# A frame encoder whose steps are laid out in another phase, with two slots' products on GpSimd

## The edit

The order of the items and of each engine's work within a step is another. VectorE begins a step with the value products of sequence s and makes the scores of s + 1 behind the output of s - 1; the last layer's scores and values (`last_scores`, `last_values`) lie elsewhere. TensorE does all of `second` behind the embedding item, and `residual` right behind OT. ScalarE scales queries, keys and values of s + 2 and takes KV0 and KV1 at the end of its step, behind a new semaphore `last_done`. `inv` has two buffers. GpSimd makes the products of slots 8 and 9, for scores and for values; VectorE makes those of slots 0 to 7 and all sums.

```diff
-        var, root, inv = (sb(n, [NT, 3, K]) for n in ("var", "root", "inv"))
+        var, root, inv = sb("var", [NT, 3, K]), sb("root", [NT, 3, K]), sb("inv", [NT, 2, 3, K])
...
-        SLOTS = range(-2, NB + 2)
-        STATS = range(-1, NB + 2)
+        SLOTS = range(-3, NB + 2)
+        STATS = range(-3, NB + 1)
+        stat = lambda s: START + s + 4
         is_seq = lambda f: 0 <= f < NB
         half = lambda par: slice(64 * par, 64 * par + 64)
         cols = lambda j: slice(j * NT, (j + 1) * NT)
-        STEPS = (("HT", -2), ("KV0", -2), ("KV1", -2), ("XT", -1), ("Q0", 1), ("H0", -1), ("H1", -1), ("H2", -1), ("Q1", 1),
-                 ("Q2", 1), ("E", 2), ("OT", 0))
+        STEPS = (("H0", -1), ("H1", -1), ("H2", -1), ("E", 3), ("OT", 0), ("HT", -1), ("Q0", 2), ("Q1", 2), ("XT", 0), ("Q2", 2),
+                 ("KV0", -1), ("KV1", -1))
+        inverse = lambda n, f: inv[:, (f - 3, f, f + 1)[n] % 2, n, :]
...
-        def query_products(q, u):
+        def query_products(eng, q, u):
 
             to = prod[:, first_pair(q) * D:first_pair(q + 1) * D].rearrange("p (k f) -> p k f", f=D)
-            return nc.vector.tensor_tensor(to, qk[:, u, 0:q + 1, D:2 * D], bc(qk[:, u, q, 0:D], q + 1, 1), ALU.mult)
-
-        def value_products(q, u):
+            return eng.tensor_tensor(to, qk[:, u, 0:q + 1, D:2 * D], bc(qk[:, u, q, 0:D], q + 1, 1), ALU.mult)
+
+        def value_products(eng, q, u):
 
             to = prod[:, first_pair(q) * D:first_pair(q + 1) * D].rearrange("p (h f k) -> p h f k", h=NH, f=HD)
-            return nc.vector.tensor_tensor(to, v[:, u, :, 0:q + 1].rearrange("p (h f) k -> p h f k", h=NH),
+            return eng.tensor_tensor(to, v[:, u, :, 0:q + 1].rearrange("p (h f) k -> p h f k", h=NH),
                                      bc(e[:, q, :, 0:q + 1], HD, 2), ALU.mult)
...
+            for f in range(NB):
+                u = f % 2
+                pool.wait_ge(products_made, START + f + 1)
+                for q in ON_POOL:
+                    ins = query_products(nc.gpsimd, q, u)
+                ins.then_inc(pool_scores, 1)
+                pool.wait_ge(values_open, START + f + 1)
+                for q in ON_POOL:
+                    ins = value_products(nc.gpsimd, q, u)
+                ins.then_inc(pool_values, 1)
...
                     if is_seq(s + ahead):
                         item(what, s + ahead)
-                    if is_seq(s - 1):
-                        if what == "H2":
-                            second(s - 1, range(8), (0,))
-                        elif what == "Q1":
-                            second(s - 1, range(8), (1,))
-                        elif what == "Q2":
-                            second(s - 1, (8, 9), (0, 1))
-                if is_seq(s):
-                    residual(s)
+                    if what == "E" and is_seq(s - 1):
+                        second(s - 1, range(8), (0,))
+                        second(s - 1, range(8), (1,))
+                        second(s - 1, (8, 9), (0, 1))
+                    if what == "OT" and is_seq(s):
+                        residual(s)
...
-                    i, u = int(what[1]), f % 2
+                    i, u, by = int(what[1]), f % 2, inverse(0, f)
+                    act.wait_ge(inverted, stat(f - 3))
...
                     slots = (0, 8) if what == "KV0" else (8, 10)
+                    act.wait_ge(last_done, START + f)
...
             for s in SLOTS:
+                steps(s, ("H0", "H1", "H2", "E", "OT"))
                 if is_seq(s - 1):
-                    square_residual(s - 1)
+                    square_output(s - 1)
+                if is_seq(s):
+                    square_residual(s)
                 if s in STATS:
+                    act.wait_ge(inverted, stat(s - 1))
                     nc.scalar.copy(root[0:1, 0, 0:1], core.eps[0:1, 0:1]).then_inc(squared, 1)
-                steps(s, ("HT",))
+                steps(s, ("HT", "Q0"))
                 if s in STATS:
-                    act.wait_ge(summed, START + s + 2)
+                    act.wait_ge(summed, stat(s))
                     nc.scalar.activation(root[:, :, :], var[:, :, :], ACT.Sqrt, bias=core.eps[0:NT, 0:1], scale=1.0 / D).then_inc(
                         rooted, 1)
-                    act.wait_ge(inverted, START + s + 2)
-                steps(s, ("KV0", "KV1", "XT"))
-                if is_seq(s):
-                    act.wait_ge(centered, START + s + 1)
-                    nc.scalar.activation(e[:, :, :, :], e[:, :, :, :], ACT.Exp, scale=float(HD) ** -0.5).then_inc(exp_done, 1)
-                steps(s, ("Q0",))
+                steps(s, ("Q1",))
                 if is_seq(s - 2):
                     act.wait_ge(centered2, START + s - 1)
                     nc.scalar.activation(s2[:, :, 0:K], s2[:, :, 0:K], ACT.Exp, scale=float(HD) ** -0.5).then_inc(exp2_done, 1)
-                steps(s, ("H0", "H1", "H2", "Q1", "Q2", "E", "OT"))
-                if is_seq(s - 1):
-                    square_output(s - 1)
+                if is_seq(s + 1):
+                    act.wait_ge(centered, START + s + 2)
+                    nc.scalar.activation(e[:, :, :, :], e[:, :, :, :], ACT.Exp, scale=float(HD) ** -0.5).then_inc(exp_done, 1)
+                steps(s, ("XT", "Q2", "KV0", "KV1"))
...
             def score_products(f):
                 dve.wait_ge(biased, START + f + 1)
                 for q in range(K):
-                    ins = query_products(q, f % 2)
+                    if q not in ON_POOL:
+                        ins = query_products(nc.vector, q, f % 2)
                 ins.then_inc(products_made, 1)
 
             def spreads(s):
-                dve.wait_ge(squared, START + s + 2)
+                dve.wait_ge(squared, stat(s))
                 nc.vector.tensor_reduce(var[:, :, :], sq[:, :, :, :], AX, ALU.add).then_inc(summed, 1)
 
             def invert(s):
-                dve.wait_ge(rooted, START + s + 2)
-                nc.vector.reciprocal(inv[:, :, :], root[:, :, :]).then_inc(inverted, 1)
+                dve.wait_ge(rooted, stat(s))
+                nc.vector.reciprocal(inv[:, s % 2, :, :], root[:, :, :]).then_inc(inverted, 1)
 
             def scale_residual(f):
-                dve.wait_ge(inverted, START + f + 3)
+                dve.wait_ge(inverted, stat(f))
                 if f:
...
+                    if q == ON_POOL[0]:
+                        dve.wait_ge(pool_values, START + f + 1)
...
             for s in SLOTS:
                 if is_seq(s):
-                    score_products(s)
-                    dve.wait_ge(products_made, START + s + 1)
-                    sum_scores(range(5))
-                if s in STATS:
-                    spreads(s)
-                if is_seq(s):
-                    sum_scores(range(5, 8))
-                if s in STATS:
-                    invert(s)
-                if is_seq(s - 1):
-                    scale_residual(s - 1)
-                if is_seq(s):
-                    own_done(sum_scores((8, 9)))
-                    subtract_maxima(s)
-                if is_seq(s - 2):
-                    dve.wait_ge(inverted, START + s + 2)
-                    last_scores(s - 2)
-                if is_seq(s):
                     dve.wait_ge(exp_done, START + s + 1)
                     for q in range(K):
-                        value_products(q, s % 2)
+                        if q not in ON_POOL:
+                            value_products(nc.vector, q, s % 2)
                     own_done(nc.vector.tensor_reduce(sums[:, :, :], e[:, :, :, :], AX, ALU.add))
-                    own_done(nc.vector.reciprocal(sums[:, :, :], sums[:, :, :]))
-                if is_seq(s - 2):
-                    last_values(s - 2)
-                if is_seq(s):
+                    nc.vector.reciprocal(sums[:, :, :], sums[:, :, :]).then_inc(values_open, 1)
+                    dve.wait_ge(values_open, START + s + 1)
                     contexts(s)
                 if is_seq(s - 1):
                     take_output(s - 1)
                 if is_seq(s + 1):
                     add_bias(s + 1)
+                    score_products(s + 1)
+                if is_seq(s - 2):
+                    last_scores(s - 2)
+                if is_seq(s + 1):
+                    dve.wait_ge(products_made, START + s + 2)
+                    own_done(sum_scores(range(5)))
+                if s in STATS:
+                    spreads(s)
+                if is_seq(s + 1):
+                    own_done(sum_scores(range(5, 8)))
+                if s in STATS:
+                    invert(s)
+                if is_seq(s):
+                    scale_residual(s)
+                if is_seq(s + 1):
+                    dve.wait_ge(pool_scores, START + s + 2)
+                    own_done(sum_scores(ON_POOL))
+                    subtract_maxima(s + 1)
+                if is_seq(s - 2):
+                    last_values(s - 2).then_inc(last_done, 1)
```

(24 more changed lines are left out.)

## The program it belongs to

```python
win = x_clean[:, jnp.clip(idx, 0)] * valid[None, :, :, None]
h = win.reshape(B * P, K, D) @ w_in + b_in
h = h + _sinusoidal_pe(K, D_MODEL)[None]
...
for l in range(N_LAYERS):
    hn = _layernorm(h, ln1_g[l], ln1_b[l])
    qkv = hn @ wqkv[l] + bqkv[l]
    ...
    scores = jnp.einsum('nqhd,nkhd->nhqk', q, k) / jnp.sqrt(jnp.asarray(dh, h.dtype))
    attn = jax.nn.softmax(scores + causal, axis=-1)
    o = jnp.einsum('nhqk,nkhd->nqhd', attn, v).reshape(N, K, D_MODEL)
    h = h + o @ wo[l] + bo[l]
    hn = _layernorm(h, ln2_g[l], ln2_b[l])
    h = h + jax.nn.gelu(hn @ w1[l] + b1[l], approximate=False) @ w2[l] + b2[l]
z = h[:, -1] @ w_out + b_out
```

## The kernel as it stood

| what | value |
|---|---|
| time, median of 3 | 8796.1 us |
| the profiled execution: time / span | 8806.3 / 8804.4 us |
| whole span, busy: TensorE, VectorE, ScalarE, GpSimd | 6051.3, 5115.3, 3651.5, 1153.7 us |
| encoder, 300 to 2200 us, busy: TensorE, VectorE, ScalarE, GpSimd | 1585.0, 1757.5, 1101.4, 0.0 us of 1900 |
| steps in that stretch (56 to 57 of each instruction); one step | 56.4; 33.7 us |
| granted TensorE clock in that stretch | 0.58 of full speed |
| VectorE there: sums of weights, reciprocal, scaling of contexts (mean of one) | 0.56, 0.40, 0.82 us |
| VectorE there, idle before it takes the second MLP product | 44.4 us |
| GpSimd, a product of 128x576 in a later stage (mean of one) | 1.46 us |

### One profiled run, no edit

How to read it: one execution, slowest core, us unless ns; L and a number is a source line. 1 busy time by engine, 2 the same in 40 slices (tenths; PEclk the granted TensorE clock), 3 DMA queues, 4 the chain that set the end, 5 groups by cost and what they waited for, 6 DMA issues and landing times. The chain is left out here.

```text
span 8804.4 us, 88841 instructions
## 1 busy us (share of the span) xinstructions
PE 6051.3 (69%) x27714; PEld 4354.8 (49%) x27714; DVE 5115.3 (58%) x10701; ACT 3651.5 (41%) x9940; POOL 1153.7 (13%) x1212
## 2 busy tenths in 40 slices
PE   6888888888778882629997093647775666665456
PEld 5666766666556661516665082334443333433323
DVE  7999999999233332053335013238887666666746
ACT  4555565555323330112222022436665566566200
POOL 0000000000000006610001771000000000000375
PEclk6555565655555555555555555558887555555555
DMA  1000000000000001410000150000000000000022
GB/s 23 1 1 1 1 1 1 1 1 1 1 1 0 0 0 43 105 41 0 0 0 33 27 149 31 0 3 1 1 1 3 0 0 0 0 0 0 20 61 82
DMA packets 161165, 139.76 MB, mean 16 GB/s; under 512 B 95663, under 2 KB 140402, under 8 KB 158926
## 3 DMA queue, kind: packets, MB, share of 16 engines
q1 hardware_dynamic: 130990, 110.86, 4.5%
q0 software_dynamic: 29856, 25.02, 1.3%
HBM read 94.20 MB, written 41.11 MB: 15 GB/s over the span
## 5 line engine op out<-in xcount | busy, mean ns | idle before, releaser
L2780 PE MATMUL L0t_bW<-L0t_w,L0t_hidden 128*124 128x64 f32 (+1 forms) x2560 | 522.5, 386 | 120.8 <-ACT L0t_hidden L2825 120.8
L2780 PEld LDWEIGHTS L0t_bW<-L0t_w,L0t_hidden 128*124 128x124 f32 x2560 | 482.0, 290 | 185.2 <-ACT L0t_hidden L2825 132.8
L2337 ACT ACTIVATE L2f_probs<-L2f_probs,L2f_negmax 124x124 f32<-124x124 f32 x1024 | 316.4, 388 | 95.2 <-DVE L2f_negmax L2414 94.7
L2815 ACT ACTIVATE L0t_qk<-L0t_bP,L0t_inv 124x128 f32<-124x128 f32 x640 | 241.4, 377 | 274.3 <-PE L0t_bP L2728 273.9
L1412 ACT ACTIVATE L3a_probs<-L3a_probs,L3a_negmax 124x124 f32<-124x124 f32 x512 | 196.4, 385 | 254.0 <-DVE L3a_negmax L1480 254.0
L360 ACT ACTIVATE L1a_probs<-L1a_bS,L1a_negmax 124x124 f32<-124x124 f32 x512 | 178.3, 375 | 289.0 <-DVE L1a_negmax L395 289.0
L3083 POOL MEMSET L0z_xT<- 1x496 f32 x2 | 1.0, 506 | 2231.4 <-POOLq L60 2231.3
L2948 DVE TENSOR_REDUCE L0t_score<-L0t_prod 124x4 f32<-124x64 f32 (+9 forms) x640 | 289.7, 512 | 2.2
L2658 DVE TENSOR_TENSOR L0t_prod<-L0t_v,L0t_e 124x64 f32<-124x64 f32 (+9 forms) x640 | 286.1, 520 | 3.5 <-ACT L0t_e L2870 3.5
L2653 DVE TENSOR_TENSOR L0t_prod<-L0t_qk 124x64 f32<-124x64 f32 (+9 forms) x640 | 284.2, 516 | 2.2
L2961 DVE TENSOR_REDUCE L0t_o<-L0t_prod 124x64 f32<-124x64 f32 (+9 forms) x640 | 278.3, 508 | 0.1
(11 more groups left out here) (798 smaller groups left out, 16453.1 us busy)
## 6 DMA issues: line engine op xcount, KB each, us to landing
L1f_w<-in_L1f_w SPq DMA_DIRECT2D x188, 128.0 KB, 2.1
L3f_w<-in_L3f_w SPq DMA_DIRECT2D x93, 195.0 KB
L0f_w<-in_L0f_w SPq DMA_DIRECT2D x140, 128.0 KB, 2.1
L1f_sorted<-L1f_zeros SPq DMA_DIRECT2D x4, 1527.5 KB, 10.8
L1f_xs<-L1f_sorted SPq DMA_DIRECT2D x47, 130.0 KB, 2.5
L0f_sorted<-L0f_zeros SPq DMA_DIRECT2D x4, 1137.5 KB, 8.4
L0f_xs<-L0f_sorted SPq DMA_DIRECT2D x35, 130.0 KB, 2.4
L0t_frames<-in_L0t_frames SPq DMA_DIRECT2D x8, 532.0 KB, 13.6
```

The lines of the kernel that those rows point to most:

```text
L2337: ins = nc.scalar.activation(p, p, ACT.Exp, bias=negmax[:, s % 2, n, e:e + 1])
L2780: mm = nc.tensor.matmul(region(k), hidden[:, k % 2, m, cols(k // 2)], w2[:, m, 0:width(k)], start=False, stop=(m == 1), skip_group_check=True)
L2815: nc.scalar.activation(qk[:, u, k, :], pair[0:NT, k % 2, at:at + 2 * D], ACT.Copy, scale=inv[:, 0, k:k + 1])
```

## On the chip

Run time stayed within half a per cent, up by 0.49%.

The changed kernel takes 8842.5 us (median of 6 runs, 8828.29 to 8856.42) against 8801.88 us for the kernel before beside it: 1.0049 times the time, with a 95% interval of 1.0036 to 1.0062. It is slower by 0.5%, some 40 us. The forecast had the direction; its 150 us were nearly four times what was measured.

What follows compares the result with a forecast made beforehand. A once-a-step loop through all engines, by the single residual PSUM buffer, was to bind: 29.5 us of VectorE + 6.4 us wait = 36 us a step, 2.3 us more, about 150 us over 64 steps; predicted 8950 us, range 8800 to 9060.

Steps and rivals of the forecast that it cites:

- its 150 us: Whole kernel: a step 2.3 us longer than before, over 64 steps about 150 us more.
- 3.1 us of products a step: VectorE, encoder: products of slots 8 and 9 taken away twice, 1.55 us each time, 3.1 us in all.
- the wait of 6.4 us: VectorE, each step: after its 9.1 us of work it waits some 6.4 us until the output can be taken.
- a chain of 15.5 us: From last-layer key and value copies through gelu table, two gelus, embedding and second MLP product to the output: 15.5 us.
- 9.1 us of VectorE's work: VectorE beside that chain: value products 4.5 - 1.55, context sums 4.35, sums, reciprocal and scaling 1.8 us; 9.1 us.
- the forecast of 36 us: Encoder step after the change: 29.5 us of VectorE plus 6.4 us of wait, 36 us, 2.3 more than before.
- 29.5 us: VectorE's need in a step after the change, with its short gaps, were nothing else to bind: about 29.5 us.
- hide: GpSimd's products, about 1.5 us each by the nearest row, hide in VectorE's wait or behind other work.

## Review

### Why the forecast had the direction and not the size

**The main cause of the outcome.** The residual stream has one pair of PSUM banks, so a loop through all engines runs once a step: output taken, residual, statistics, scaling, MLP, output taken. The new order puts TensorE's second MLP product in one piece at the end of it, and VectorE waits there 4.1 us a step, where it had waited 0.8 us. That eats what the change wins: VectorE is busy 29.9 instead of 31.2 us a step and no longer waits 1.1 us for ScalarE's squares, but the step grew from 33.8 to 34.65 us. The order alone, with GpSimd taken out again, is as slow (8845.4 us, 1.0050 times before; the whole change 8842.5 us, 1.0049). How slow is decided by TensorE's clock. In 14 of 58 steps the product runs at the full 2.4 GHz in 4.6 us, VectorE waits 1.5 us, and the step takes 32.0 us, less than before; in 44 the product spends most of its time at 1.2 GHz and takes 8.05 us (8.7 at most), VectorE waits 5.0 us, and the step takes 35.5 us. Before, the product met the lower clock too, in 52 of 58 steps, but in pieces between other items, and VectorE hardly waited for it.

**Right: a wait takes the place of the saving.** The forecast took 3.1 us of products a step from VectorE and held that a wait for the second product would use them up. The wait is there, and giving all ten slots back to VectorE left the time where it was. But that is right for the value products only (1.55 us): they fall into the wait, which was 1.4 us shorter in steps of either kind with them back. The score products (another 1.55 us) lie on the loop and would have counted; that handing them over won nothing is luck, since GpSimd slowed VectorE there by 1.4 us a step, as told below. ScalarE's pieces of the chain to the output were as forecast: key and value copies 2.1 us (1222.31 to 1224.39 in the trace after), gelu table 1.28 us, gelus 2.37 us.

**Wrong: one clock for all steps.** The step that failed is the wait of 6.4 us, a chain of 15.5 us less 9.1 us of VectorE's work. The chain ends with "the embedding, 2.3 us, and only after it the second MLP product, 8.2 us busy, nearer 9 with its starts", taken for all steps. (Its pieces add up to 15.1 us with 8.2 us and 15.9 with 9.) Those lengths came from the trace of before, where the second product's granted clock was 0.50 to 0.63 in 52 of 58 steps. After, the embedding took 1.3 us in nearly all steps and the second product 4.6 us in 14 and 8.05 us in 44. From the first copy to the output the chain took 14.3 us in a half-clock step and 10.6 us in a full-clock one, beside 9.2 us of VectorE's work in both; the mean wait was 4.1 us. That half-clock steps of 35.5 us come near the forecast of 36 is partly luck: the wait in them was 5.0 instead of 6.4 us, and the rest of the step 30.5 instead of 29.5 us, since GpSimd's effect on VectorE was put at nothing (without it the rest took 29.1 us). In numbers: 14 steps of 32.0 instead of 36 us are 56 us of the miss, 44 steps of 35.5 instead of 36 another 22 us. The remaining 30 or so lie in the few steps in which the pipeline fills and drains and in scatter between executions, which the traces don't separate.

**Missed: what GpSimd does to VectorE.** The forecast let GpSimd's products "hide". Their time does, but they slow VectorE. While GpSimd multiplies the two slots' queries and keys, VectorE's product for the last layer's scores takes 2.00 instead of 0.89 us and their scaling 0.50 instead of 0.20: 1.4 us a step. They are on the loop: without this collision the full-clock step took 30.7 instead of 32.0 us. GpSimd's second product stretches as well (2.19 us; 1.54 us once VectorE only sums beside it), and VectorE's sum of 124x704 beside it stays at the 0.89 us of before. The lengths fit taking turns by whole instructions: GpSimd's first product starts at 1206.43 and takes 1.40 us, and VectorE's, started at 1206.59, ends at 1208.59, 0.76 us after that, little less than its own 0.89 us. The Trainium skill states this rule ("SBUF — State Buffer", Who interferes with whom): VectorE instructions with two SBUF inputs contend with GpSimd instructions that read SBUF, over a pair of ports that is locked for one of them, and on trn2 reductions don't contend. The trace agrees on both counts: 2.00 for 0.89 us with two inputs, 0.89 us as before for the sum.

**What the collision was worth.** With the last layer's scores moved ahead of the score products, so that GpSimd works beside sums, the kernel took 8610.8 us, 2.2% less than before. Of the 232 us off the changed kernel 64 x 1.4 = 90 are the collision; the other 140 came with the clock, as 57 of 58 steps then ran the second product at full speed. Adding the same 1.4 us as plain extra products brought the time back to 8856.5 us with 39 half-clock steps, and adding only 0.5 us to 8753.6 us with 38. GpSimd works beside sums in all three, so it isn't its place that sets the clock.

**What stays open.** Why TensorE falls to half clock in a step of 31.1 us in 38 cases of 58 and in a step of 30.7 in one is not shown. It changed when only VectorE's work in a step was lengthened (57 full-clock steps, with 0.5 us more 20) and when only TensorE got more to do (six products a step that nobody reads raised them from 14 to 36); no rule follows from that. GpSimd's products in the old order weren't tried, nor the last layer's scores in front without GpSimd.

### What to carry to other kernels

Before taking work from the busiest engine, follow the loop that runs through a single buffer once a step, and add up what the new order puts in a row on it; a wait there can eat the saving whole. Durations of TensorE belong to the clock at which the trace took them: forecast such a step at both levels, and expect a mix. Put GpSimd's two-input work beside VectorE's reductions, not beside its two-input products: here moving one call took 1.4 us a step off the loop, 90 us. The other 140 us that came with it hung on the clock, and 0.5 us more work in a step took most of them away again.

### What the runs showed of the hardware that was not expected

- Continuous work did not keep the clock up: from 1261 to 1268 us of the changed kernel TensorE was busy 7.00 of 7.00 us at a granted 0.51 (1.2 GHz), after two microseconds of equally dense work at 1.00 (2.4 GHz). In the kernel before it stayed at 0.50 from 1213 to 1226 us, busy 13.00 of 13.00 us. The Trainium skill's page "TensorE: Matmul & The Clock Gate" (Why this matters for your kernels) advises to avoid idle gaps between bursts. Filling the gap did give more steps at full clock (36 instead of 14 of 58), so the runs agree so far, but dense work alone was not enough here.
- 0.5 us more in a step of 30.7 us cost 143 us over 64 steps (126 by the ratios), some 2 us a step: about four times its length, the rest by the clock.
- GpSimd's product of 124x640 float32 took 1.45 us (values) and 1.54 us (scores) undisturbed, against 0.81 us for the same product on VectorE in the kernel before.
